# Feed-forward quotients and products of the first batch moved to VectorE, with a new order of all engines' calls

## The diff under test

1. `hidden_units(0)`, `(1)` and `hidden_product(0)`, `(1)` are DVE's. POOL has neither any more; h_t_d and qh_d go, and h_t and qh count all four. DVE's `hidden_units(n)` now waits for `hidden_halves(n - 2)` (h_h) where it waited for `hidden_clipped(n - 2)`.
2. The lists of DVE, ACT, POOL and PE are in another order. No other step is added or left out.
3. Dummy matmuls: 42 in three calls (4 ahead of the scores of cross-attention, 20 and 18 in the feed-forward) instead of 86 in six.

The order that SP issues its transfers in is the same. The diff, with the lists (calls that follow each other in a list are joined on one line; a call whose place changes stands once with - and once with +):

```diff
     pool.tensor_tensor(pr[:, kc, :, q].rearrange("p h t -> p t h"), ex[:, i % 4],
        rden[:, i].unsqueeze(2).to_broadcast([KP, HALF, H]), ALU.mult).then_inc(s["prob"], 1)
 
-  def hidden_units(n):
-    b, f = n // 2, n % 2
-    pool.wait_ge(s["h_inv"], b + 1)
-    wait(pool, s["h_r"], n - 1)
-    pool.tensor_tensor(blocks(h_t[:, n % 2]), blocks(hid[:, b, f * FH:(f + 1) * FH]),
-         spread(b_inv[:, f * HB:(f + 1) * HB], HB), ALU.mult).then_inc(s["h_t"], 1)
-
-  def hidden_product(n):
-    b, f = n // 2, n % 2
-    pool.wait_ge(s["h_r"], n + 1)
-    pool.tensor_tensor(blocks(qh[:, b, f * FH:(f + 1) * FH]), blocks(h_r[:, n % 2]),
-         spread(h_sc8[:, b, f * HB:(f + 1) * HB], HB), ALU.mult).then_inc(s["qh"], 1)
-
  deviation(s["a_var"], s["a_rstd"], 1, 0, slice(0, B)); own_heads(own4, QUAD * DH, 2); bias_parts(0)
  bias_parts(1); weight_units(0); weight_units(1)
+ weight_product(0)
  deviation(s["c_var"], s["c_rstd"], 1, 1, slice(0, 1))
- weight_product(0)
  deviation(s["c_var"], s["c_rstd"], 2, 1, slice(1, 2)); weight_units(2); weight_units(3)
+ weight_product(1); weight_product(2); weight_units(4)
  normalise(0); normalise(1)
- weight_product(1); weight_units(4); weight_product(2)
  normalise(2); normalise(3); normalise(4); normalise(5)
+ normalise(6)
  weight_product(3)
+ normalise(7)
  deviation(s["f_var"], s["f_rstd"], 1, 2, slice(0, 1))
- normalise(6); normalise(7)
  normalise(8); normalise(9); normalise(10); normalise(11)
+ weight_units(5)
  deviation(s["f_var"], s["f_rstd"], 2, 2, slice(1, 2))
- hidden_units(0); weight_units(5); hidden_units(1); hidden_product(0)
  weight_product(4); weight_product(5)
- hidden_product(1)
 
             @block.vector
             def _(dve):
...
 
     b, f = n // 2, n % 2
     dve.wait_ge(s["h_inv"], b + 1)
-    dve.wait_ge(s["h_r"], n - 1)
+    wait(dve, s["h_h"], n - 1)
     dve.tensor_tensor(blocks(h_t[:, f]), blocks(hid[:, b, f * FH:(f + 1) * FH]),
-        spread(b_inv[:, f * HB:(f + 1) * HB], HB), ALU.mult).then_inc(s["h_t_d"], 1)
+        spread(b_inv[:, f * HB:(f + 1) * HB], HB), ALU.mult).then_inc(s["h_t"], 1)
 
   def hidden_product(n):
     b, f = n // 2, n % 2
     dve.wait_ge(s["h_r"], n + 1)
     dve.tensor_tensor(blocks(qh[:, b, f * FH:(f + 1) * FH]), blocks(h_r[:, n % 2]),
-        spread(h_sc8[:, b, f * HB:(f + 1) * HB], HB), ALU.mult).then_inc(s["qh_d"], 1)
+        spread(h_sc8[:, b, f * HB:(f + 1) * HB], HB), ALU.mult).then_inc(s["qh"], 1)
 
   def hidden_rounded(n):
     r = n % 2
...
  self_queries(); weight_amax(0); row_max(0, 0)
+ weight_top(0, 1)
  row_max(0, 1)
- weight_top(0, 1)
  row_max(1, 0); row_max(1, 1)
+ weight_scales(0, 1)
  weight_amax(1)
- weight_scales(0, 1)
  weight_amax(2)
+ weight_rounded(0)
  self_outputs(0)
+ masks(); weight_clipped(0)
  self_outputs(1)
- masks()
  variance(1, 0)
- weight_rounded(0); weight_rounded(1); weight_clipped(0)
  weight_top(1, 2)
+ variance(1, 1)
  cross_inputs(0); weight_scales(1, 2)
- variance(1, 1)
  cross_inputs(1)
+ weight_rounded(1); queries()
  weight_clipped(1)
- queries(); weight_rounded(2)
  key_max(0); key_max(1)
+ weight_rounded(2)
  weight_clipped(2); head_sum(0)
- head_sum(1)
  key_max(2); key_max(3)
+ head_sum(1)
  head_sum(2); head_sum(3); key_max(4); key_max(5)
+ weight_rounded(3)
  head_sum(4)
- head_sum(5)
  key_max(6); key_max(7)
- weight_rounded(3)
+ weight_clipped(3)
  weight_rounded(4)
+ head_sum(5)
  head_sum(6); key_max(8)
- weight_clipped(3)
  key_max(9)
+ weight_clipped(4)
  head_sum(7); head_sum(8); variance(2, 0)
- head_sum(9)
  key_max(10); key_max(11); input_units(0)
+ head_sum(9); input_rounded(0)
  inverse(9)
- input_rounded(0)
  head_sum(10); inverse(10); head_sum(11)
- weight_clipped(4)
+ inverse(11)
  hidden(0)
- inverse(11)
+ hidden(1)
  hidden_amax(0)
- hidden(1)
  hidden_amax(1); hidden_scales(0); variance(2, 1)
+ hidden_units(0); hidden_units(1)
  input_units(1)
+ hidden_rounded(0)
  input_rounded(1)
- hidden_rounded(0)
  weight_rounded(5); hidden_rounded(1); hidden_clipped(0); hidden_clipped(1)
+ hidden_product(0); hidden_product(1); weight_clipped(5)
  hidden(2); hidden_amax(2)
- weight_clipped(5)
  hidden(3); hidden_amax(3); hidden_scales(1)
...
  hidden_units(3); hidden_rounded(2); hidden_clipped(2)
+ hidden_rounded(3)
  hidden_product(2)
- hidden_rounded(3)
  hidden_clipped(3); hidden_product(3); output(0)
...
     act.activation(silu[:, n % 2], ps, ACT.Silu, scale=alpha[0:TOK, 0:1]).then_inc(s["silu"], 1)
 
   def hidden_halves(n):
-    if n < 2:
-        act.wait_ge(s["h_t"], n + 1)
-    else:
-        act.wait_ge(s["h_t_d"], n - 1)
+    act.wait_ge(s["h_t"], n + 1)
     act.activation(h_h[:, n % 2], upper(h_t[:, n % 2]), ACT.Identity, scale=FP4_SCALE).then_inc(s["h_h"], 1)
 
   def hidden_T(n):
...
  self_inputs(); self_keys(); self_queries()
+ self_values(); keys(0)
  maxima(0)
- self_values()
  self_exp(0, 0); maxima(1)
- keys(0)
+ keys(1)
  self_exp(0, 1)
- keys(1)
+ values(0)
  self_exp(1, 0)
+ weight_halves(0)
  self_exp(1, 1)
- values(0)
+ weight_halves(1)
  self_inverse(0)
- weight_halves(0)
+ values(1)
  self_inverse(1)
- weight_halves(1); values(1)
  residual(1, 0); keys(2)
- inputs(0)
+ residual(1, 1)
  values(2); weight_copy(0)
- residual(1, 1)
+ inputs(0); keys(3)
  queries(0)
+ inputs(1)
  weight_halves(2)
- inputs(1); weight_halves(3); keys(3)
  exp(0); exp(1)
+ queries(1)
  inverse(0)
- inverse(1)
  exp(2); exp(3)
- queries(1)
+ inverse(1); weight_halves(3); weight_halves(4)
  inverse(2)
+ inverse(3)
  exp(4); exp(5); weight_copy(1)
- inverse(3)
  inverse(4)
- weight_halves(4)
  exp(6); exp(7); inverse(5); inverse(6)
+ outputs(0)
  exp(8)
- outputs(0)
  exp(9); inverse(7)
- inverse(8)
  weight_copy(2); residual(2, 0)
+ inverse(8)
  weight_copy(3)
+ values(3); input_halves(0)
  exp(10); exp(11)
- input_halves(0); values(3)
  inputs_T(0); gated(0); gated(1); outputs(1); residual(2, 1)
- input_halves(1)
+ weight_halves(5)
  hidden_halves(0); hidden_halves(1)
+ input_halves(1)
  inputs_T(1)
- weight_halves(5)
  gated(2); gated(3)
+ weight_copy(4)
  hidden_T(0)
- weight_copy(4)
+ hidden_T(1); weight_copy(5)
  hidden_halves(2); hidden_halves(3)
- weight_copy(5); hidden_T(1)
  hidden_T(2); hidden_T(3)
 
...
 
   def hidden_T(n):
     b, f = n // 2, n % 2
-    if n < 2:
-        pe.wait_ge(s["qh"], n + 1)
-    else:
-        pe.wait_ge(s["qh_d"], n - 1)
+    pe.wait_ge(s["qh"], n + 1)
     ps = (mid, w0, ho, w0)[n].take("hT", n + 1).bitcast(BF16)
     for j in range(FH // P):
         o = f * FH + j * P
...
 
   pe.wait_ge(s["still"], 1)
  constants()
- keep_warm(4, w1)
  self_inputs()
- keep_warm(10, ho)
   self_projection(0, w0.take("a_qz", 1), s["a_q_ps"])
   self_projection(1, w1.take("a_kT", 1), s["a_k_ps"])
+ self_value()
  score_rows(0, 0); score_rows(0, 1)
- self_value()
+ weight_row(0, 1); key(0)
  score_rows(1, 0)
- weight_row(0, 1)
+ weight_global(0, 1)
  score_rows(1, 1); maxima(0)
- key(0)
+ key(1)
  score_columns(0, 0); score_columns(0, 1)
- weight_global(0, 1)
  maxima(1)
- key(1)
+ value(0)
  score_columns(1, 0)
+ value(1)
  score_columns(1, 1)
- value(0)
  self_heads(0); self_heads(1); self_carry(0); self_project(0)
- value(1)
+ self_carry(1); weight_row(1, 2); self_project(1); weight_global(1, 2)
  key(2)
- weight_row(1, 2); weight_global(1, 2); self_carry(1)
+ value(2)
  inputs(0)
- value(2); self_project(1)
  weight_T(0); key(3); query(0)
- keep_warm(10, mid)
  inputs(1)
+ keep_warm(4, ho)
  score(0); score(1); less_max(0)
...
  less_max(1); score(2); score(3)
+ carry(0)
  less_max(2)
- carry(0)
  less_max(3)
+ weight_T(1)
  score(4); score(5); less_max(4)
+ heads(0, 0)
  less_max(5)
- weight_T(1)
  score(6); score(7)
- heads(0, 0)
  less_max(6)
+ heads(0, 1)
  less_max(7)
- heads(0, 1)
+ weight_T(2)
  score(8)
- weight_T(2)
  score(9)
+ heads(0, 2)
  less_max(8)
- heads(0, 2)
  less_max(9); project(0); score(10); score(11); less_max(10); weight_T(3)
+ value(3)
  less_max(11)
- value(3); keep_warm(24, mid)
+ heads(1, 0)
  inputs_T(0)
+ carry(1)
  gate_up(0)
- heads(1, 0); carry(1)
  gate_up(1); heads(1, 1); heads(1, 2); project(1); inputs_T(1)
+ weight_T(4)
  gate_up(2); gate_up(3)
- weight_T(4)
+ keep_warm(20, ho)
  hidden_T(0)
- keep_warm(34, ho)
+ hidden_T(1)
  weight_T(5)
- keep_warm(4, w0); hidden_T(1)
+ down(0); keep_warm(18, w0)
  hidden_T(2)
- down(0)
  hidden_T(3); down(1)
 
```

More of the change, by code:

```diff
@@ L164, in decoder_layer @@
             "f_var", "f_rstd", "x_t", "x_h", "x_q", "xT_ps", "xT", "gate", "up", "silu", "hid",
-            "h_amax", "h_inv", "h_t", "h_t_d", "h_h", "h_round", "h_r", "qh", "qh_d", "hT_ps", "hT", "down", "out")}
+            "h_amax", "h_inv", "h_t", "h_h", "h_round", "h_r", "qh", "hT_ps", "hT", "down", "out")}
         in_x, in_bias, in_rows, in_mask, in_gs = (sem("in_" + n) for n in ("x", "bias", "rows", "mask", "gs"))
@@ L304, in _ @@
                 weight_units(3)
+                weight_product(1)
+                weight_product(2)
+                weight_units(4)
                 normalise(0)
```

(69 more changed lines are left out.)

22 lines of the change are left out of this document (11 added, 11 removed).

## The program it belongs to

```python
x = x + self_attention(layernorm(x))                    # 16 heads of 16; two scores per head barred
x = x + cross_attention(layernorm(x), ctx, ctx, mask)   # 375 keys; softmax over the HEADS (axis=1)
x = x + ffn(layernorm(x))

def nvfp4_linear(x, w, s_in):      # fake quantisation in blocks of 16 along the contraction
    s_w = FP8_MAX * FP4_MAX / max|w|
    return fake_quant(x, s_in) @ fake_quant(w, s_w).T
def fake_quant(x, gs):             # per block: sc = amax/6*gs rounded to fp8, dq = sc8/gs
    a = clip(|x| / dq, 0, 6)       # the quotient ("units")
    return sign(x) * nearest_fp4(a) * dq      # the product
ffn(x) = nvfp4_linear(silu(nvfp4_linear(x, gate_w)) * nvfp4_linear(x, up_w), down_w)   # 256 -> 1024 -> 256
```

## Where the time went without the edit

| what | us |
|---|---|
| runs | 128.63, 132.5, 127.66 (median 128.63) |
| the profiled execution's own time | 127.69 |
| its span (slowest core, core 4) | 125.7 |
| spans of the eight cores | 122.6 to 125.7 |
| busy: PE, DVE, ACT, POOL | 90.5, 100.4, 57.5, 61.2 |

### Profiler output for the unedited kernel

The page is one execution under the profiler, slowest core; times in us unless marked ns, Lnnn a source line. Parts: engine busy times, 40 slices in busy tenths (PEclk is TensorE's granted clock), DMA queues, the critical chain, the costliest instruction groups (busy, mean ns, idle before and its releaser), DMA issues.

```text
span 125.7 us, 2223 instructions; the slowest of 8 cores (122.6 to 125.7 us)
## 1 busy us (share of the span) xinstructions
PE 90.5 (72%) x842; PEld 63.1 (50%) x842; DVE 100.4 (80%) x198; ACT 57.5 (46%) x111; POOL 61.2 (49%) x66
## 2 busy tenths in 40 slices
PE   0549799999948946999899999834995004883491
PEld 0449666688727553755466656522672002282480
DVE  6964799996589975897799899999939783999811
ACT  4010183683831519558996385824322008440910
POOL 5278900009191076059998647933540940782000
PEclk9999999999999999999999999996589755599559
DMA  2997999950000000000000000000000000000011
GB/s 86 241 241 216 345 241 279 308 150 5 0 0 0 0 0 8 0 0 3 0 0 5 0 5 0 0 0 0 0 5 0 3 0 0 0 0 0 0 37 37
DMA packets 2408, 6.95 MB, mean 55 GB/s; under 512 B 268, under 2 KB 492, under 8 KB 2014
## 3 DMA queue, kind: packets, MB, share of 16 engines
q1 hardware_dynamic: 2386, 6.81, 18.9%
q10 hardware_dynamic: 12, 0.02, 0.0%
HBM read 6.59 MB, written 0.23 MB: 54 GB/s over the span
## 4 chain that ended last, share of the span: by engine, by line
DVE 39%; PE 32%; issue 15%; POOL 6%; ACT 5%; POOLq 0%; DVEq 0%
DVE den L503 6%; PE scores L1136 5%; DVE negmax L497 4%; DVE b_sc L511 3%; PE M L1223 3%; POOL rstd L255 3%; PE W L976 2%; PE scores L1145 2%; PE scores L1130 2%; PE scores L1033 2%; DVE xn L382 2%; DVE raw_w L540 2%; DVE b_sm L512 2%; ACT w_h L752 2%; POOL q_w L266 1%
## 5 line engine op out<-in xcount | busy, mean ns | idle before, releaser
L278 POOL TENSOR_TENSOR pr<-ex_room,rden 125x896 f32<-125x896 f32 x12 | 20.6, 1742 | 12.3 <-ACT rden L794 6.5
L261 POOL TENSOR_TENSOR w_t<-raw_w,w_inv 128x1024 f32<-128x1024 f32 x6 | 11.6, 1932 | 12.8 <-DVE w_inv L423 12.4
L497 DVE TENSOR_REDUCE negmax<-scores 125x56 bf16<-125x896 f32 x12 | 12.9, 1085 | 1.4 <-PE scores L1136 1.3
L503 DVE TENSOR_REDUCE den<-ex_room 125x56 f32<-125x896 f32 x12 | 12.7, 1075 | 1.6 <-ACT ex_room L787 1.5
L787 ACT ACTIVATE ex_room<-scores 125x896 f32<-125x896 f32 x12 | 10.8, 917 | 5.6 <-PE scores L1145 5.4
L255 POOL TENSOR_TENSOR rstd<-varp,minus_half 112x1 f32<-112x1 f32 (+1 forms) x5 | 3.7, 733 | 18.7 <-DVE varp L379 16.5
L1136 PE MATMUL scores<-qz,kT 64*125 64x224 f32 x96 | 12.3, 375 | 0.0
L266 POOL TENSOR_TENSOR q_w<-w_r,w_sc 128x1024 bf16<-128x1024 bf16 x6 | 11.5, 1911 | 0.7 <-DVE w_r L429 0.7
L1136 PEld LDWEIGHTS scores<-qz,kT 64*125 64x125 f32 x96 | 8.1, 183 | 4.0 <-issue 4.0
L1145 PE MATMUL scores<-negmax,identb 125*125 125x448 bf16 x24 | 6.8, 374 | 1.1 <-DVE negmax L497 0.8
L1130 PE MATMUL scores<-bars,identb 125*125 125x448 bf16 x24 | 6.9, 368 | 1.0 <-DVE qz L490 1.0
(11 more groups left out here) (217 smaller groups left out, 228.5 us busy)
## 6 DMA issues: line engine op xcount, KB each, us to landing
raw_w<-ffn_w SPq DMA_DIRECT2D x3, 1024.0 KB, 13.5
aw<-a_w SPq DMA_DIRECT2D x4, 256.0 KB, 5.5
cw<-c_w SPq DMA_DIRECT2D x4, 256.0 KB, 14.4
ctxT<-ctx_t SPq DMA_DIRECT2D x2, 375.0 KB, 12.6
mask<-mask_t SPq DMA_DIRECT2D x1, 328.1 KB
xs<-x SPq DMA_DIRECT2D x1, 224.0 KB, 3.0
out<-xn SPq DMA_DIRECT2D x2, 112.0 KB, 1.8
w_t<-bias_cols ACTq DMA_DIRECT2D x1, 4.0 KB
```

Of the source, the lines that this page charges most:

```text
L261: pool.tensor_tensor(blocks(w_t[:, i % 2]), blocks(piece(raw_w, i)), spread(piece_blocks(w_inv, i), WC // BLK), ALU.mult).then_inc(s["w_t" ...
L278: pool.tensor_tensor(pr[:, kc, :, q].rearrange("p h t -> p t h"), ex[:, i % 4], rden[:, i].unsqueeze(2).to_broadcast([KP, HALF, H]), ALU.m ...
L497: dve.tensor_reduce(negmax[:, i], scores[0:KP, 2 * r:2 * r + 2, 0:8 * HALF].rearrange("p j (t h) -> p t j h", h=8), AX.XY, ALU.max, negate ...
L503: dve.tensor_reduce(den[:, i], ex[:, i % 4], AX.X, ALU.add).then_inc(s["sum"], 1)
```

## Measured

Faster: a run takes 8.9% less time than it did.

The changed kernel takes 117.03 us (median of 115.64, 117.04, 117.03, 117.04), the kernel before 128.36 us (four runs). The ratio of the two is 0.911, 95% interval 0.903 to 0.920: faster by 8.9%. The forecast was 118.6 us within 116.0 to 123.5. Ratios leave out executions that are several per cent longer than the rest: here the 132.5 us of the kernel before, and three of the six of e9.

What follows compares the result with a forecast made beforehand. DVE was busiest (100.4 of 125.7 us), but no engine's work alone set the time, so list order could gain. Gains 3.6 - 0.4 + 3.3 + 1.9 + 1.6 = 10.0 gave span 115.7, time 118.6 us, range 116 to 123.5.

Steps and rivals of the forecast that it cites:

- signs of being wrong: Pairs of steps over 5.2 us, quotients over 0.8 us each, or first scores later than 47.
- Part 1: Up to cross-attention's first scores: `self_project(1)` ahead of `weight_global(1, 2)` brings them from 48.44 to 44.8, gain 3.6 us.
- Part 2: Cross-attention to `input_units(0)`: 29.0 us becomes 29.4, loss 0.4; ACT's weight halves make `exp(4)` late by 1.1 us.
- Part 3: To the end of `hidden_scales(0)`: 17.8 us becomes 14.5, gain 3.3, from a lost 1.5 us hold and PE's order.
- The larger part is the order on PE: Feed-forward: `heads(1, 0)` and `carry(1)` ahead of both `gate_up` halves end DVE's 2 us idle before `hidden(1)`.
- Part 4: To the end of `hidden_scales(1)`, 18.5 us before: gain 1.9 us, after 0.6 for quotients and POOL's work holding each other.
- term for the held quotient: DVE's moved quotients beside POOL's deviation: holds between nothing and 1.9 us, taken as 0.6, the deviation waiting for one quotient.
- rival A: Quotient waits for the deviation, `b_sc` for `weight_product(4)`; `qx` 1.3 to 1.9 late, 119.3 to 119.9 us; chance 0.12.
- Part 5: Tail, 10.4 us before: `down(0)` over before the last products, ending at 115.0, 8.8 us; gain 1.6.
- Rival D: Clock falls inside cross-attention with fewer dummies, 3.8 us more per pair, 23 for six: about 141 us; chance 0.03.
- B: Rival: ACT is late at each later pair of exponentials, cross-attention takes 33.4 us, time 122.6 us; chance 0.13.
- C: Rival: POOL's weight quotients and products hold DVE in their new places, 8 of 10 us lost, about 127; chance 0.06.

Runs made afterwards that it cites:

- e9: Changed kernel with old 4 and 10 front dummies, 24 bridge dummies for 4, `hidden_units(1)` behind `input_units(1)`: six runs, 113.47 to 127.69 us; ratio 0.894 from three.
- e8: Changed kernel with the old bridge order on PE, `variance(1, 1)` behind `weight_scales(1, 2)` on DVE, ACT's copies in old order: 120.27 us, ratio 0.939.
- e1: The changed kernel itself, run again as yardstick: 117.05 us, ratio 0.916 to the kernel before.
- e4: Changed kernel with the old 4 and 10 dummies back at the front, 56 in all: 115.61 us, ratio 0.906.
- e7: Changed kernel with `heads(1, 0)` and `carry(1)` put back between `gate_up(0)` and `gate_up(1)` on PE: 116.77 us, ratio 0.916.
- e6: Changed kernel with DVE's `hidden_units(1)` behind `input_units(1)` and ACT's `input_halves(1)` ahead of `hidden_halves(1)`: 115.41 us, ratio 0.903.
- e10: Changed kernel with none of its 42 dummies: 118.17 us, ratio 0.927.
- e11: Changed kernel with `down(0)` back between `hidden_T(2)` and `hidden_T(3)`, and the 18 dummies ahead of `hidden_T(2)`: 118.10 us, ratio 0.926.
- e5: Changed kernel with 24 dummies instead of 4 ahead of the first cross-attention scores, 62 in all: 115.67 us, ratio 0.904.
- e2: Changed kernel's new order, but the first batch's quotients and products made by POOL again: 116.80 us, ratio 0.915.
- e3: Kernel before, in its old order with 86 dummies, but the first batch's quotients and products moved to DVE: 128.54 us, ratio 1.0075.

## Review

### Why the prediction came out as it did

The sign was as forecast, the time is within the range, and the span gained 11.8 us against 10.0. Its steps were not all right, and the errors partly cancel. Of its signs of being wrong one came true: a quotient lasts 2.91 us, over the 0.8 that it named.

*Part 1.* Right in mechanism; right in size on seven cores (44.6 to 44.9 for 44.8) and 1.1 us too large on the slowest. `self_project(1)` at 35.3 and the free copy are there. e8 brings back a part of the old bridge and costs about 1.2 us of span, 3.2 us of time with the clock; the rest of the gain, the free copy's above all, was not tried by itself. Wrong for the slowest core was "the front of the kernel adds nothing": there 15 of 16 projection matmuls are at 0.37 us, and its first scores are 1 us late. In the e1 profile the core whose first scores come at 45.94 has 15 of them as well. I had counted dummies only where they stand on the path, and not what the following matmuls cost without them; but e4 gives back only about 0.3 us of the time with the old dummies, and before, cores had up to 10 of them too.

*Part 2.* I forecast a loss of 0.4 through ACT's work ahead of `exp(4)`; it is a gain of 1.0, on every core. `exp(4)` starts at 59.47, right behind its last wait (`less_max(4)`, 58.76 to 59.35), so ACT isn't late. Wrong was also "DVE has the same reductions in it": `head_sum(9)`, 1.08 us, now stands behind `input_units(0)` (78.33 above) and counts in part 3. And three waits of DVE for exponentials are gone, of 0.18, 0.64 and 0.72 us; the last of them before was

```profile
62.83 2.08 DVE L503 TENSOR_REDUCE den<-ex_room 125x56 f32<-125x896 f32 x2 [0.72 <-ACT ex_room L787]
```

Against these stand 1.1 us more in the scale and clip steps of the weights, of which six lie here instead of four, and 0.8 us more of waiting for scores. No experiment tried these steps one by one.

*Part 3.* The gain was there, 3.9 for 3.3, but my reason for its larger part failed. I had missed a second hold before, of 1.4 us, while POOL's instruction at 83.82 ran (to 85.61); after, the same clip takes 0.23 us (79.58 above):

```profile
84.07 1.62 DVE L429 TENSOR_SCALAR x_r<-x_r 112x256 bf16<-112x256 f16 x1
```

With this and the scale step's 1.5, `qx` ends 2.4 us earlier after the start of the stage, although `head_sum(9)` now lies ahead of it. "The larger part is the order on PE" is refuted by e7: with heads and carry back between the gates nothing is lost at full clock, and 0.8 to 1.0 us at half. Before, the clock was at half there, and the steps (1.72 us where 0.97 does) were longer than the wait in which they lie. I had read the idle time at 93.36 as order, though the slices of the earlier trace rows show the clock at half exactly there.

*Part 4.* The term for the held quotient was wrong. I priced it at 0.6 between nothing and 1.9; the quotient waits 2.2 us, and e6 shows 1.6 on the path. So rival A, at 0.12, was nearer in its mechanism, though not in its time and not in every step: it had the quotient wait for the deviation and `b_sc` for `weight_product(4)`, and the quotient waited for both while `b_sc` was free (0.24 us at 94.45). The rule that I set beside it (the Trainium skill, SBUF — State Buffer, Who interferes with whom) has the traces' agreement in that a VectorE instruction with two SBUF inputs does wait for GpSimd; the measured wait is longer than the one instruction that it speaks of. The rows that I took instead were of instructions with an operand in PSUM, which by that rule do not contend; they were no neighbours in the sense that mattered. That the part still came out near the forecast, 16.3 for 16.6, is luck: I took this stage at half clock throughout, and PE's work up to `project(1)` runs at full clock, so `variance(2, 1)` starts at once behind the scales (89.30), where I had it wait 1.2 us.

*Part 5.* Right: nothing of `down(0)` is behind the last product, and the clock is up. e10 prices the clock at 0.7 us of span, and e11 both together at 1.2 to 2.4.

*The time beside the span.* I added 0.9 for the median over the profiled run. It was 1.4 this time, and e5, where it is 0.4, shows most of the cause: a core that enters cross-attention at half clock. Rival D named that place and was wrong by its size: one fall costs about 2 us on a core, not a half clock through the stage. B and C didn't happen.

### What to carry over

Where several engines run lists in order, look for the instruction in each list at which a later, ready step is held back; here the new order was worth 11 us, and which engine does an element-wise step was worth nothing (e2, e3). When an element-wise step moves between VectorE and GpSimd, count what the other engine has queued at that place: the waiting moves with it. And when dummies are removed, price the real matmuls behind each of them at both clock levels and for the slowest of all cores (e5, e10), since a span that seven cores keep doesn't help if the eighth loses its clock.
